# Attention of two heads at a time by step tables, row maxima turned by four transposes, and fillers in four stretches

## The diff under test

- Two heads form a duo. Each context step multiplies both heads' tile of exponentials at once, one into partitions 0 to 63, one into 64 to 127, seven steps for a duo; one output product of 98 x 130 per query tile serves both heads.
- The order of TensorE's work is read from tables that give each tile of the maxima, turn, projection, context step, copy and output a step number. Scores, turns and late projections share a ring of three banks; maximum tiles and outputs share two slots of two banks. Exponentials have three buffers in place of two.
- The maxima of a head are turned by four transposes into two rows of 392, and ScalarE copies them straight into Qs; the eight transfers go.
- Four tiles of the maxima are direct in place of six. The last duo's division and sum are eight scalar_tensor_tensor instructions, whose results are transposed tile by tile.
- Fillers: 2 more in the norm ahead of the first experts, 1 more after their first layer, 4 after the projections, 5 ahead of the fifth tile, 6 in place of 4 after the last output.

```diff
-ROUNDS = (KT + 1) // 2
-DIRECT = 6
+DUOS = HEADS // 2
+SLOTS = 3
+BOTH = 2 * (D + 1)
+DIRECT = 4
 POOL_KEYS = (0, 2, 4, 5)
...
+BY_LANES = 8
+FIRST_STEP = -4
+TILE_STEPS = (-4, -4, -4, -4, -2, -1, 0, 1, 3, 3, 5, 6, 9, 10, 11, 14,
+              15, 17, 18, 20, 21, 22, 24, 26, 28, 31, 32, 34, 37, 37, 41, 44)
+TURN_STEPS = (-2, 5, 11, 18, 22, 32, 38, 48)
+PROJECTION_STEPS = (-4, -4, -1)
+VALUE_STEP = 2
+CONTEXT_STEPS = ((9, 9, 9, 16, 16, 20, 20),
+                 (25, 30, 30, 35, 35, 35, 39),
+                 (46, 46, 46, 46, 48, 48, 48),
+                 (55, 56, 56, 56, 56, 56, 56))
+COPY_STEPS = (20, 39, 48, 56)
+OUT_STEPS = (42, 50, 52, 56)
 LOWEST = -44.0
-WARM_START, WARM_WEIGHTS, WARM_CONSTANTS, WARM_ROWS, WARM_STACKS = 11, 3, 2, 4, 2
+WARM_START, WARM_WEIGHTS, WARM_CONSTANTS, WARM_ROWS, WARM_STACKS = 11, 3, 2, 4, 3
+WARM_PARTS, WARM_KEYS, WARM_SUM = 4, 5, 6
...
-        PT = sb("PT", [TK, 2, KT, HALF])
+        VB = sb("VB", [128, DUOS, BOTH])
...
+        STEPS = range(FIRST_STEP, HEADS * KT + 1)
+        def at_step(steps, s):
+            return [n for n, step in enumerate(steps) if step == s]
+        ORDER, SLOTTED = [], []
+        for s in STEPS:
+            if 0 <= s < HEADS * KT:
+                ORDER.append(("score", s))
+            ORDER += [("turn", n) for n in at_step(TURN_STEPS, s)] + [("project", n) for n in at_step(PROJECTION_STEPS, s)]
+            SLOTTED += [("tile", k) for k in at_step(TILE_STEPS, s)] + [("out", m) for m in at_step(OUT_STEPS, s)]
+        RING_AT = {item: i for i, item in enumerate(ORDER)}
+        SLOT_AT = {item: i for i, item in enumerate(SLOTTED)}
+        def ring_bank(kind, n):
+            return SCORE_BANKS[RING_AT[kind, n] % len(SCORE_BANKS)]
+        def slot(kind, n):
+            return MAX_SLOTS[SLOT_AT[kind, n] % 2]
...
-            norm(MOE0, gate_sums, 0)
+            norm(MOE0, gate_sums, 2)
...
+            busy(WARM_PARTS, CTX_BANK)
+            def ring_free(kind, n):
+                at = RING_AT[kind, n]
+                if at >= len(SCORE_BANKS):
+                    pe.wait_ge(ring_done, at - len(SCORE_BANKS) + 1)
+                elif SCORE_BANKS[at] == HT_BANK:
+                    pe.wait_ge(out_started, 1)
+            def slot_free(kind, n):
+                at = SLOT_AT[kind, n]
+                if at >= 2:
+                    pe.wait_ge(max_done, at - 2 + 1)
+            def stack_in(n):
+                pe.wait_ge(queries_in[n], 16 * 3)
+                pe.wait_ge(keys_in[n], 16 * 3)
+            def max_tile(k):
+                n, t = divmod(k, NT)
+                slot_free("tile", k)
+                if k == NT:
+                    busy(WARM_KEYS, CTX_BANK)
+                if n > 0 and t == 0:
+                    stack_in(n)
+                for c in range(2):
+                    dst = P[0:T, slot("tile", k)[c], 0:HALF]
+                    if k < 2:
+                        pe.wait_ge(qk_lo[0], min(2 * k + c + 1, 3))
+                    if k < DIRECT:
+                        pairs = ((0, KH), (0, KL), (1, KH))
+                        for i, (q, key) in enumerate(pairs):
+                            if k == 0:
+                                pe.wait_ge(apart, q + 1)
+                                pe.wait_ge(qk_hi if key is KH else qk_lo[0], c + 2)
+                            last = mm(dst, QZ[:, q, t * T:(t + 1) * T], key[:, 0, c * HALF:(c + 1) * HALF], i == 0, i == len(pairs) - 1)
+                    else:
+                        last = mm(dst, Qs[0:3 * R, n, t * T:(t + 1) * T], Ks[0:3 * R, n, c * HALF:(c + 1) * HALF])
+                last.then_inc(max_full, 1)
             def max_turn(n):
                 pe.wait_ge(mhl_ready, n + 1)
-                if n == 0:
-                    pe.wait_ge(out_started, 1)
+                ring_free("turn", n)
+                turned = P[:, ring_bank("turn", n), :]
+                if n < BY_LANES:
+                    for t in range(NT):
+                        last = nc.tensor.transpose(turned[0:2, t * T:(t + 1) * T], mhl[:, n % 2, 2 * t:2 * t + 2].bitcast(F32), A("ident", T)[:, 0:T])
                 else:
...
+                    last = nc.tensor.transpose(turned[0:2 * NT, 0:T], mhl[:, n % 2, :].bitcast(F32), A("ident", T)[:, 0:T])
+                last.then_inc(ring_full, 1)
+            def project(n):
+                ring_free("project", n)
+                projection(bank(ring_bank("project", n)), n, 1).then_inc(ring_full, 1)
+            def score(s):
+                n, u = divmod(s, KT)
                 if u == 0:
...
+                    if n < BY_LANES:
+                        pe.wait_ge(ring_done, RING_AT["turn", n] + 1)
+                    else:
+                        pe.wait_ge(max_in[n], 16)
                     if n == 0:
+                        stack_in(n)
+                ring_free("score", s)
+                mm(P[0:TK, ring_bank("score", s), 0:HALF], Ks[:, n, u * TK:(u + 1) * TK], Qs[:, n, :]).then_inc(ring_full, 1)
+            def context(m, j):
+                pe.wait_ge(ring_done, RING_AT["score", KT * (2 * m + 1) + j] + 1)
+                if j == 0:
+                    if m == 0:
                         pe.wait_ge(xv_done, 1)
-                    elif CTX_BANK[n] == CTX_BANK[n - 1]:
-                        pe.wait_ge(ctx_done, n)
                     else:
-
-                        pe.wait_ge(max_done, HEADS * NT)
+                        pe.wait_ge(ctx_done, m)
                 for h in range(2):
-                    j = min(2 * r + h, KT - 1)
-                    span = slice(0, HALF) if r < ROUNDS - 1 else slice(h * QUARTER, (h + 1) * QUARTER)
-                    last = mm(P[h * D:(h + 1) * D, CTX_BANK[n], span], XV[:, j, :], PT[:, n % 2, j, span], r == 0, r == ROUNDS - 1,
+                    last = mm(P[h * D:(h + 1) * D, CTX_BANK, 0:HALF], XV[:, j, :], PT[(2 * m + h) % SLOTS][:, j, :], j == 0, j == KT - 1,
                               skip_group_check=True)
-                if r == ROUNDS - 1:
+                if j == KT - 1:
                     last.then_inc(av_done, 1)
...
+            def head_out(m):
+                slot_free("out", m)
+                pe.wait_ge(ctx_done, m + 1)
+                if m == 0:
                     pe.wait_ge(vb_ready, 1)
-                else:
-                    pe.wait_ge(proj_done, n)
                 for t in range(NT):
...
+                    dst = P[0:T, slot("out", m)[t // 2], t % 2 * BOTH:(t % 2 + 1) * BOTH]
+                    last = mm(dst, CT[:, m % 2, t * T:(t + 1) * T], VB[:, m, :])
+                last.then_inc(max_full, 1)
...
+            for s in STEPS:
+                if 0 <= s < HEADS * KT:
+                    score(s)
+                for n in at_step(TURN_STEPS, s):
+                    max_turn(n)
+                for k in at_step(TILE_STEPS, s):
+                    max_tile(k)
+                for n in at_step(PROJECTION_STEPS, s):
+                    project(n)
+                if s == VALUE_STEP:
                     turn_values()
...
+                for m in range(DUOS):
+                    for j in at_step(CONTEXT_STEPS[m], s):
+                        context(m, j)
+                if s == HEADS * KT:
+                    busy(2, IDLE_BANK)
+                for m in at_step(OUT_STEPS, s):
+                    head_out(m)
+            busy(WARM_SUM, IDLE_BANK)
...
-            pe.wait_ge(out_ready, 1)
-            to_features(OUTT_BANK, OUT).then_inc(outT_full, 1)
+            to_features(OUTT_BANK, OUT, summed).then_inc(outT_full, 1)
...
             def max_rows(n):
...
+                turned = P[:, ring_bank("turn", n), :]
+                scalar.wait_ge(ring_full, RING_AT["turn", n] + 1)
+                if n < BY_LANES:
+                    nc.scalar.activation(Qs[3 * R:3 * R + 2, n, :], turned[0:2, 0:HALF], ACT.Copy).then_inc(ring_done, 1)
+                else:
+                    if n >= BY_LANES + 2:
+                        scalar.wait_ge(max_in[n - 2], 16)
+                    nc.scalar.activation(mT[:, n % 2, :], turned[0:2 * NT, 0:T], ACT.Copy).then_inc(ring_done, 1)
...
+            def head_values(m):
+                b0 = slot("out", m)[0]
+                vector.wait_ge(max_full, SLOT_AT["out", m] + 1)
+                got = P[0:T, b0:b0 + 2, 0:2 * BOTH].rearrange("p b (k d) -> p b k d", d=D + 1)
+                step(nc.vector.reciprocal(zi[:, m % 2, :, :], got[:, :, :, D]))
                 own()
...
+                return got
+            def divide(m):
+                got = head_values(m)
+                if m >= 2:
+                    vector.wait_ge(added, 2 * (m - 1))
+                nc.vector.tensor_tensor(part[:, m % 2, :, :, :], got[:, :, :, 0:D], zi[:, m % 2, :, :].unsqueeze(3).broadcast_to([T, 2, NT, D]),
+                                        ALU.mult).then_inc(max_done, 1)
...
+            got = head_values(DUOS - 1)
+            vector.wait_ge(added, 2 * (DUOS - 1))
+            for h in range(2):
```

(186 more changed lines are left out.)

92 lines of the change are left out of this document (26 added, 66 removed).

## The program it belongs to

```
def _L1_attn_ref(x, Q, K, VO):            # x: (4, 784, 64) after a layer norm; Q, K: (8, 32, 64); VO: (8, 64, 64)
    q = einsum('btd,hrd->bhtr', x, Q)
    k = einsum('bud,hrd->bhur', x, K)
    scores = einsum('bhtr,bhur->bhtu', q, k) / sqrt(64)
    attn = softmax(scores, axis=-1)
    ctx = einsum('bhtu,bud->bhtd', attn, x)
    return einsum('bhtd,hde->bte', ctx, VO)
h = h + _L1_attn_ref(_layernorm(h), Q, K, VO)
h = h + _L1_ffn_ref(_layernorm(h), ...)   # router, two of eight experts, gelu
```

## The kernel as it stood

| | |
|---|---|
| time, median of 3 runs | 137.93 us (137.63 to 138.63) |
| the profiled execution, its own time | 137.77 us |
| its span on the slowest core | 135.9 us (cores 134.3 to 135.9) |
| PE busy | 124.8 us, 92% (679 instructions) |
| PEld, DVE, ACT, POOL busy | 66.6, 75.1, 69.2, 29.1 us |
| PE in the chain that ended last | 66% of the span; DVE 11%, ACT 10%, DMA 6% |
| granted TensorE clock | 1.000 on this core, 0.984 to 1.000 on all |
| stretch 65 to 115 us | PE busy in 49.9 of 50 us |

### One profiled run, no edit

The page is one execution under the profiler, slowest core; times in us unless marked ns, Lnnn a source line. Parts: engine busy times, 40 slices in busy tenths (PEclk is TensorE's granted clock), DMA queues, the critical chain, the costliest instruction groups (busy, mean ns, idle before and its releaser), DMA issues.

```text
span 135.9 us, 2072 instructions; the slowest of 8 cores (134.3 to 135.9 us)
## 1 busy us (share of the span) xinstructions
PE 124.8 (92%) x679; PEld 66.6 (49%) x679; DVE 75.1 (55%) x201; ACT 69.2 (51%) x160; POOL 29.1 (21%) x41
## 2 busy tenths in 40 slices
PE   7989999878899998999899999999999999989960
PEld 2347625435554464675664546464545345446530
DVE  0284574926954345599955767585856010357460
ACT  3004797586795158505755645545555675027500
POOL 8940030605100010952800002020201020300300
PEclk9999999999999999999999999999999999999999
DMA  2999910000000000671651013140000000000002
GB/s 45 265 275 282 256 36 2 0 2 0 0 0 5 0 0 21 158 219 44 179 133 38 12 45 89 33 106 1 0 1 2 1 5 0 5 0 0 0 5 89
DMA packets 3979, 8.00 MB, mean 59 GB/s; under 512 B 1052, under 2 KB 2332, under 8 KB 3968
## 3 DMA queue, kind: packets, MB, share of 16 engines
q1 hardware_dynamic: 3440, 6.51, 18.2%
q0 software_dynamic: 384, 1.20, 3.4%
q10 hardware_dynamic: 144, 0.15, 0.4%
HBM read 3.92 MB, written 0.30 MB: 31 GB/s over the span
## 4 chain that ended last, share of the span: by engine, by line
PE 66%; DVE 11%; ACT 10%; DMA 6%; issue 2%; SPq 1%; DVEq 0%; ACTq 0%
PE P L586 64%; DMA XF<-xf 6%; ACT rs L415 2%; ACT rs L417 2%; DVE nmx L1236 1%; DVE xhat L1105 1%; ACT sq L425 1%; ACT L432 1%; DVE eb3r L1142 1%; DVE above L1176 1%; SPq L311 1%; ACT act L457 1%; DVE tokens L1062 1%; DVE gate_below L1171 1%; ACT tokens L445 0%
## 5 line engine op out<-in xcount | busy, mean ns | idle before, releaser
L1236 DVE TENSOR_REDUCE nmx<-P 98x1 f32<-98x784 f32 x32 | 30.9, 974 | 14.2 <-PE P L586 13.6
L556 ACT ACTIVATE PT<-P 112x392 f32<-112x392 f32 x56 | 25.7, 493 | 18.0 <-PE P L586 17.9
L586 PE MATMUL P<-PT,XV 112*64 112x392 f32 (+1 forms) x128 | 25.1, 475 | 0.0
L586 PE MATMUL P<-Qs,Ks 98*112 98x392 f32 x56 | 21.2, 396 | 0.0
L586 PE MATMUL P<-zeros 128*128 128x512 bf16 x63 | 19.7, 425 | 1.3 <-DVE zeros L1019 1.0
L586 PE MATMUL P<-Ks,Qs 96*98 96x392 f32 x52 | 17.0, 351 | 0.1
L586 PEld LDWEIGHTS P<-Qs,Ks 98*112 98x112 f32 x56 | 9.4, 175 | 14.4 <-ACT PT L556 12.6
L398 POOL TENSOR_TENSOR OUT<-OUT,part 98x256 f32<-98x256 f32 x7 | 5.1, 727 | 45.7 <-DVE part L1255 45.7
L586 PEld LDWEIGHTS P<-PT,XV 112*64 112x64 f32 x128 | 6.5, 135 | 8.5 <-issue 8.4
L586 PEld LDWEIGHTS P<-zeros 128*128 128x128 bf16 x63 | 5.8, 108 | 8.5 <-issue 3.6
L586 PEld LDWEIGHTS P<-Ks,Qs 96*98 96x98 f32 x52 | 8.3, 165 | 1.7 <-DVE nmx L1236 1.4
(11 more groups left out here) (209 smaller groups left out, 177.7 us busy)
## 6 DMA issues: line engine op xcount, KB each, us to landing
Qs<-QH SPq DMA_DIRECT2D x16, 49.0 KB, 1.9
Ks<-KH POOLq DMA_DIRECT2D x8, 98.0 KB, 2.8
Ks<-KH SPq DMA_DIRECT2D x8, 98.0 KB, 2.2
weights_moe<-table_moe SPq DMA_DIRECT2D x1, 640.5 KB, 11.3
XT<-xt SPq DMA_DIRECT2D x2, 294.0 KB
XF<-xf SPq DMA_DIRECT2D x2, 294.0 KB, 7.8
weights_att<-table_att SPq DMA_DIRECT2D x1, 544.5 KB, 12.6
weights_mid<-table_mid SPq DMA_DIRECT2D x1, 516.5 KB, 9.2
```

What stands on the lines that cost most here:

```text
L556: nc.scalar.activation(PT[:, n % 2, u, :], P[0:TK, score_bank(k), 0:HALF], ACT.Exp, scale=float(D) ** -0.5).then_inc(exp_done, 1)
L586: return nc.tensor.matmul(dst, lhsT, rhs, start=start, stop=stop, **more)
L1236: nc.vector.tensor_reduce(nmx[:, n % 2, t:t + 1], P[0:T, b0:b0 + 2, 0:HALF], AX.XY, ALU.max, negate=True).then_inc(max_done, 1)
```

## Measured

Change in run time: -3.9%.

The kernel after took 132.48 us (median of 4 runs, 132.3 to 132.95) against 137.78 us (137.63 to 138.63) for the kernel before on the same chip: a ratio of 0.9614, 95% interval 0.958 to 0.9649. That is 5.3 us faster, where 2.2 us were forecast (from 137.93 to 135.7 us).

What follows compares the result with a forecast made beforehand. TensorE was taken to bound the kernel where the change acts. Terms of -2.0, -0.9, -2.5 and +2.8 us sum to -2.6 us; in-order waits give back some 0.4 us, so 135.7 us, range 133.6 to 138.2 us.

Steps and rivals of the forecast that it cites:

- TensorE bounds the attention: From the first maximum product at 53.45 us to the last head's output, the chain was called almost all TensorE.
- Contexts: Context products in the attention: full pairs alone, 28 at 0.87 us, take 24.4 against 25.3 us, -0.9 us.
- Scores start 3 us earlier with two tiles fewer: Start of the attention's scores: from 65.87 us with eight tiles done to near 63 us with six, net about -2.0 us.
- the two owed tiles: Maximum tiles still undone when scores start, six being done by then; claimed to cost 0.8 us.
- The price of a direct product: Direct maximum products on TensorE: 7.20 / 34 = 0.21 us each; removing 12 and adding 4 products gives -1.7 us.
- Output products: Attention outputs: sixteen of twice the columns take 4.5 us where 32 took 7.2, -2.7 us, 2.5 ahead of the end.
- Turns: Transposes of the heads' maxima: eight turns of four in place of eight single ones add about +2.8 us.
- the transfers were covered: The eight transfers of the maxima that go away were already covered by other products.
- Ring, fillers and last sum: Ring of three banks, slots, fillers in waits and last sum in eight small instructions: about zero together.
- The way to the other side: TensorE stands in order at unready turns and scores, fillers delay products: 5 us, 140.3 us; slower by over 1%, chance 0.14.

## Review

### Why the prediction was wrong in size

The forecast was 135.7 us (133.6 to 138.2), 2.2 us less than the 137.93 us of the kernel before; measured were 132.48 against 137.78 us, 5.3 us less. The direction came true, the forecast had under half of the size. From the first direct product of the maxima to the last output product (the attention stretch) TensorE needed 60.9 us in place of 67.2, 6.3 us less, where a net 2.6 us were forecast.

The main cause of the measured outcome is one that the forecast did not have: the 64-column context products are grouped. TensorE goes from full-width products to them and back (a visit) 10 times in place of 30. With the context products of the new kernel spread over 25 visits, and nothing else changed, the stretch took 65.2 us in place of 60.9, 0.29 us a visit, and the kernel's ratio to the one before went from 0.9614 to 0.9885. Twenty visits fewer are thus worth about 20 x 4.3 / 15 = 5.7 us. The gain holds only with the three banks that scores, turns and late projections share: with two, and the same step tables, the kernel took 139.72 us, a ratio of 1.0075, as scores in a row then wait for exponentials of 0.5 us; and grouping inside the kernel before, with its two banks, brought 1.1 of an expected 4.3 us in the attention. It holds also only with nine of the new fillers (products of zeros), four behind the projections and five ahead of the fifth tile of the maxima: without them seven of eight cores fell to half the clock for 10 to 14 us and the kernel took 138.76 us, a ratio of 0.997. The third buffer of exponentials and the joining of two heads were not taken back on their own.

That the direction came true is luck in part. The other changes of the stretch nearly cancel (direct products -2.35, four stacked products more +0.7, output products -2.6, turns +2.45, one projection more +0.7, fillers +1.4: +0.3 us), and the end behind the last context copy grew by 0.8 us. Without the visits hardly any gain is left: the kernel with its contexts spread out is 1.2% (1.6 us) faster than the kernel before, and the five visits that it still has fewer are worth 1.4 us.

Point by point:

- TensorE bounds the attention. Right: it was busy in 49.9 of the 50 us from 65 to 115 us before, and the time followed its account.
- Contexts, forecast -0.9 us. This is the step that failed. I divided busy time by count, 0.87 us for a pair and 0.55 us for a half-width pair, and took this for the cost of the work, so that only the half-width pairs seemed to be saved, and where the pairs stand seemed to cost nothing. But half-width pairs cost no more for their columns (0.48 us to the next start where full ones have 0.81), so nothing was to be saved there. Before, each pair stood alone, and the 0.87 us held its overlap with neighbours and its entry and exit; pairs in a row take 0.66 us. The context products themselves fell by 3.0 us, and scores and stacked maxima, which stand at their edges, by 3.5 us once the four added products are taken out. The timeline of the kernel before had it in its rows: 0.81 us from a pair's start to the next score, then 0.27 where others have 0.18 us.
- Scores start 3 us earlier with two tiles fewer, net -2.0 us. Wrong too: I took a line of the chain at 65.87 us for the start of the scores. By the timeline the first score came at 63.00 us with eight tiles done, and comes now at 62.48 us with six done, so with the 0.7 us of the two owed tiles this term is nothing or a small loss. The direct products did fall by 2.35 us, but one projection more stands in this stretch (+0.7 us), and fillers and the turn took the rest. The price of a direct product was read wrongly as well: the 34 records of 7.20 us held a projection of 0.85 us beside 32 direct products, which come at 0.18 us each in a row, not 0.21. The first score of each kernel in the timeline of TensorE, before and after:

```profile
63.00 0.34 PE L586 MATMUL P<-Qs,Ks 98*112 98x392 f32 x1
...
62.48 0.43 PE L587 MATMUL P<-Qs,Ks 98*112 98x392 f32 x1
```

- Output products, -2.7 us in all. Right: 5.99 to 3.35 us, -2.64 us.
- Turns, +2.8 us. Near: 0.23 to 2.68 us, +2.45 us. That the transfers were covered was right for the old order; in the new order single transposes with a transfer cost 4.6 us of waits and, with the clock that fell behind them, 142.64 us.
- Ring, fillers and last sum about zero together. Wrong in each part: the third bank is worth 4.8% in the new order (1.0075 against 0.9614); the nine fillers, of which five stand in the stretch and cost it 1.4 us, still keep 3.6%, some 4.9 us (0.997 against 0.9614); from the last context copy to the end of the transposes the tail grew from 3.2 to 4.0 us.
- The way to the other side, in-order waits of 5 us, did not come: the waits of TensorE that the trace of the new kernel lists up to the end of the attention are two of 0.2 us. It is what happened where a bank or the direct copy of the maxima was taken away.

The account by rows: context products -3.0, scores and stacked maxima with the four added products taken out -3.5, all else +0.3 give -6.3 us, as measured, rounding aside. Of the first two together, 6.5 us, the spread-out kernel shows 5.7 us to be visits, and 0.4 us are shorter waits in the first steps of the scores (0.95 us of waits before, 0.55 after); 0.4 us stay open. The 0.8 us of the tail then come off the gain.

### What to carry to other kernels

Time a kind of product by the distance from its start to the next start, in a row and at its edges, and not by busy time over count: what it costs to enter and leave it is then visible, and is multiplied by the number of entries. Group products that use half of the array, and give the engine that feeds them enough banks to run ahead through the dense stretch, as one pays only with the other. When work is taken out of a stretch where TensorE also waits, look at what remains busy there: here nine fillers of about 0.2 us each kept the clock of the 10 to 14 us behind them.

### What the runs showed that was not expected

- A context pair in a row takes 0.66 us, alone between full-width products 0.81 us to the next start, and its neighbours pay 0.10 and 0.09 us more. Projections that use 64 rows show the same edges (0.27 us for the product ahead of them in place of 0.18); the f32 output products, full in width, are entered without (0.18 us).
- The first score behind an f32 product takes 0.26 us in place of 0.18 even where no 64-column product is near (behind the output products at 95.80 us of the kernel after). But that score starts 0.03 us after the last output product, where output products follow each other at 0.11 us, so the two together cost what they would anyway (0.29 us). Behind a context product nothing comes early, and the 0.09 us are lost.
- The same program on eight cores split: with the nine fillers out, one core kept its clock after 60 us and ended its span at 128.4 us, the seven others fell and ended at 133.8 to 136.3 us. Which core kept it changed from one execution to the next. What made it differ was not tried.
